# Reordering VectorE's weight-splitting work within a group of edge columns, with ScalarE's part two columns earlier

## The diff under test

In a group's 16 columns the four maxima move from columns 7, 8, 9, 10 to 7, 8, 10, 12, and the four low parts from columns 12, 13, 14, 15 to 9, 11, 13, 15. ScalarE makes the high part behind column 6 and no longer behind column 8. The operations themselves are the same.

```diff
-        INDEX_AT, MAX_AT, HIGH_AT, BASE_AT, CELLS_AT = 1, 7, 8, 11, 3
+        INDEX_AT, HIGH_AT, BASE_AT, CELLS_AT = 1, 6, 11, 3
+        MAX_AT, LOW_AT = (7, 8, 10, 12), (9, 11, 13, 15)
@@
                 def this_chunk(it, k, s):
-                    if MAX_AT <= s < MAX_AT + PIECES:
-                        chunk_max(it, k, s - MAX_AT)
+                    if s in MAX_AT:
+                        chunk_max(it, k, MAX_AT.index(s))
                     elif s == G - 3:
                         chunk_rows(it, k)
                     elif s == G - 1:
@@
                 def chunk_before(it, k, s):
                     if s in (0, 1, 2, 5):
                         {0: chunk_floor, 1: chunk_exponent, 2: chunk_scale, 5: chunk_keep}[s](it, k)
-                    elif s >= G - PIECES:
-                        chunk_low(it, k, s - (G - PIECES))
+                    elif s in LOW_AT:
+                        chunk_low(it, k, LOW_AT.index(s))
```

## The computation

```python
h = relu(layernorm(x) @ W_pool.T + b_pool)
m = h[src] * edge_weight1                       # one gathered row for each edge
neigh = segment_max(m, dst, num_segments=3125)
x = x + layernorm(x) @ W_self.T + b_self + neigh @ W_neigh.T + b_neigh
xf = layernorm(x)
w_dense = softmax_of_top2(xf @ Wg + bg)
for e in range(8):                              # W1[e]: 256x1024, W2[e]: 1024x256, float32
    hid = gelu(xf @ W1[e] + b1[e])
    x += w_dense[:, e:e+1] * (hid @ W2[e] + b2[e])
```

## Baseline

| | |
|---|---|
| median of 3 runs | 1046.52 us (1044.94 to 1046.89) |
| profiled execution | 1045.82 us, span 1044.1 us |
| VectorE busy | 677.4 us, 65% |
| ScalarE busy | 488.9 us, 47% |
| GpSimd busy | 607.0 us, 58% |
| TensorE busy | 739.7 us, 71% |

### Profiler output for the unedited kernel

The page is one execution under the profiler, slowest core; times in us unless marked ns, Lnnn a source line. Parts: engine busy times, 40 slices in busy tenths (PEclk is TensorE's granted clock), DMA queues, the critical chain, the costliest instruction groups (busy, mean ns, idle before and its releaser), DMA issues. The chain is left out here.

```text
span 1044.1 us, 17374 instructions
## 1 busy us (share of the span) xinstructions
PE 739.7 (71%) x4099; PEld 494.4 (47%) x4100; DVE 677.4 (65%) x1637; ACT 488.9 (47%) x1061; POOL 607.0 (58%) x585
## 2 busy tenths in 40 slices
PE   3935444454454777767673684399999999999994
PEld 2612222232232433433342573277777777777773
DVE  4756977977887897665764567555555555555552
ACT  2524544544544655444443243445554554555452
POOL 7777777777777777777774540134444444444431
PEclk9965555555555555555555797599999999999997
DMA  7887788788888888766775696312222222222210
GB/s 246 280 290 250 249 299 315 267 286 302 273 289 295 297 319 270 242 229 222 231 232 171 221 353 219 137 32 38 33 38 42 41 43 41 41 41 41 35 15 1
DMA packets 84747, 189.65 MB, mean 182 GB/s; under 512 B 17987, under 2 KB 48154, under 8 KB 82390
## 3 DMA queue, kind: packets, MB, share of 16 engines
q1 hardware_dynamic: 50372, 115.05, 31.3%
q0 software_dynamic: 32272, 71.54, 25.6%
q10 hardware_dynamic: 2050, 2.49, 0.8%
HBM read 105.82 MB, written 85.09 MB: 183 GB/s over the span
## 5 line engine op out<-in xcount | busy, mean ns | idle before, releaser
L641 POOL DMA_INDIRECT arena<-h_rows,arena x379 | 386.6, 1020 | 115.8 <-issue 83.5
L779 ACT ACTIVATE ps<-arena 128x256 f32<-128x256 f32 x416 | 187.6, 471 | 191.5 <-DMA arena<-h_rows,arena 155.5
L1046 DVE SCALAR_TENSOR_TENSOR arena<-arena,ps 128x256 f32<-128x256 f32 x416 | 196.8, 473 | 121.2 <-ACT ps L779 114.7
L1476 POOL DMA_INDIRECT xs<-ffn_in,q_tok x56 | 58.5, 1045 | 214.5 <-ACT xs L1559 187.5
L1653 PE MATMUL ps<-arena,xs 128*128 x1344 | 157.9, 274 | 2.2 <-DVE xs L1591 2.2
L1629 PE MATMUL ps<-arena,xs 128*128 x672 | 156.7, 384 | 0.9 <-DVE xs L1572 0.9
L1653 PEld LDWEIGHTS ps<-arena,xs 128*128 128x128 f16 x1344 | 131.2, 98 | 31.9 <-issue 7.0
L1591 DVE SCALAR_TENSOR_TENSOR xs<-ps,sh,xs 128x512 f16<-128x512 f32 x112 | 78.9, 746 | 86.4 <-ACT xs L1552 86.4
L1543 ACT ACTIVATE xs<-xs 128x512 f32<-128x512 f32 x112 | 70.6, 631 | 102.7 <-DVE xs L1582 101.3
L1483 POOL DMA_INDIRECT out_dram<-xs,q_tok x56 | 88.6, 1583 | 34.7 <-ACT xs L1559 18.7
L1629 PEld LDWEIGHTS ps<-arena,xs 128*128 128x128 f16 x672 | 66.3, 99 | 69.5 <-issue 3.9
(11 more groups left out here) (260 smaller groups left out, 1092.0 us busy)
## 6 DMA issues: line engine op xcount, KB each, us to landing
running_max<-arena SPq DMA_DIRECT2D x104, 512.0 KB
arena<-in_L_ffn_W_dram SPq DMA_DIRECT2D x16, 1024.0 KB, 6.6
w_parts<-arena SPq DMA_DIRECT2D x8, 1024.0 KB, 11.0
arena<-h_rows,arena POOLq DMA_INDIRECT x379, 4.0
arena<-w_parts SPq DMA_DIRECT2D x5, 1024.0 KB, 9.1
arena<-in_L_ffn_b_dram SPq DMA_DIRECT2D x8, 512.0 KB, 6.4
early_columns<-arena SPq DMA_DIRECT2D x4, 896.0 KB, 4.8
h_rows<-arena SPq DMA_DIRECT2D x25, 128.0 KB, 3.8
```

Source lines behind the costliest of these rows:

```text
L641: pool.indirect_dma_start(gath[:, s, :], None, h_dram, bass.IndirectOffsetOnAxis(index, 0), bounds_check=last_h, oob_is_err=False)\
L779: act.activation(scaled(g, s), gath[:, s, :], ACT.Copy, scale=col(w_e, g * G + s)).then_inc(s_scaled, 1)
L1046: dve.scalar_tensor_tensor(out=run[:, k, s, :], in0=before, scalar=col(flag, g * G + s), in1=scaled(g, s), op0=ALU.add, op1=ALU.max).then_ ...
```

## Expected

The prediction took GpSimd's gathers to bound the edge stage (502 us); with 0 us on the path of the end and possible transfer shifts either way, the sum was about -0.5 us, giving 1046.0 us, range 1042.8 to 1049.0.

## Timing with the edit

Slower: a run takes 0.89% more time than it did.

The changed kernel takes 1054.22 us (median of 4 runs, 1050.09 to 1059.72) against 1045.73 us before: a ratio of 1.0089, with a 95% interval of 1.0049 to 1.0129. It is slower by some 0.9%. The profiled execution took 1050.09 us, with a span of 1048.3 us.

What follows compares the result with a forecast made beforehand.

Steps and rivals of the forecast that it cites:

- GpSimd bounds the edge stage and hardly ever waits for a buffer: Edge stage: 379 gathers take 386.6 us plus 115.8 us idle before them, 502 us in all; it ends when GpSimd's list ends.
- The high part in column 6 changes only waits of ScalarE and VectorE, which have slack: ScalarE's 1.99 us high part moves ahead; up to 1 us a group for 16 groups, on engines already idling for rows.
- ScalarE's wait for this transpose: In the group shown, ScalarE idles 0.99 us for a transpose before the high part; this should vanish behind the copy.
- VectorE's order changes nothing on the path of the end: 0 us: Edge stage: maxima and low parts keep sizes and group, only VectorE's order changes; counted as 0 us on the end's path.
- The 8 us that gathers lose beside the weight chunks come from transfers, and could grow by half: Gathers average 1020 ns against 999 after the weight chunks, 8 us lost over 379; shifted transfers may change some either way.
- the forecast's own worst case: Weight loads and row stores fall on more gathers, stretching grows by half, 4 us, to 1050.5 us; slower by over 0.2%: 0.14.
- The half microsecond of gain in the sum: The forecast's total effect on the kernel's time, about -0.5 us, after counting 0 us on the path of the end.

## Review

### Why the prediction was wrong

The forecast was no change (1046.0 us, range 1042.8 to 1049.0), and the kernel became slower by 0.9%. The main cause: four times a group VectorE makes a piece of a low part, with both tensor operands in SBUF (0.74 us), and nearly every gather that starts on GpSimd under it is held until it ends. The new order put the last of these pieces, with a normalization right behind it, over the start of a gather in 15 of 16 groups, where before that happened once (in six more a gather started as the piece was ending and was held by the normalization alone). The gathers lost 17.85 us to this in place of 8.56. With the piece's second operand a constant read from PSUM (the high part is then not subtracted) and nothing else altered, the loss fell to 1.00 us and the changed kernel took 1038.9 us, as the kernel before did with the same alteration (1038.1 us).

- *GpSimd bounds the edge stage and hardly ever waits for a buffer.* Right. The idle time before the 379 gathers rose only from 115.8 to 117.2 us, nearly all of it before the first gather, and in seven kernels the stage was 493.3 to 493.7 us plus the time by which gathers were lengthened.
- *The high part in column 6 changes only waits of ScalarE and VectorE, which have slack.* Right. With that part of the change alone the time was 1.0006 of before (0.9985 to 1.0027). ScalarE's wait for this transpose, 0.99 us in the group forecast, fell from 16 times to 3. Other waits grew or came in its place and cost nothing either. Between 80 and 450 us, first the kernel before:

```profile
ACT arena L764 <- PE ps L1319: 16.9, 16, 2.2
ACT arena L759 <- PE ps L1325: 15.3, 23, 2.2
```

```profile
ACT arena L760 <- PE ps L1326: 45.9, 24, 2.2
...
ACT arena L749 <- DVE wsc L984: 14.6, 10, 2.8
ACT arena L765 <- PE ps L1320: 5.3, 3, 2.1
```

The wait for the transpose is L764 before and L765 after; L749 is the high part, which now waits for its scale.

- *VectorE's order changes nothing on the path of the end: 0 us.* This step failed. It took VectorE to reach GpSimd only through buffers and semaphores. VectorE held GpSimd's gathers themselves, by 9.3 us more than before (17.85 in place of 8.56). With the order alone changed the kernel took 1.0120 of before (1.0090 to 1.0149), and the semaphores showed nothing of it: the delay stands as the gathers' own busy time.
- *The 8 us that gathers lose beside the weight chunks come from transfers, and could grow by half.* The size before was right (8.56 us), the cause was not, and so neither was the bound: the loss doubled, and 1054.2 us lies above the 1050.5 us of the forecast's own worst case. It was slower as in that case, but not for its reason: weight loads and row stores had no part in it. The half microsecond of gain in the sum came from no row. All transfers stayed when the second operand went to PSUM, and the loss vanished. Every lengthened gather, 26 before and 36 in the changed kernel, starts under a low part or a normalization. The trace of the kernel before had the answer: its gather of 1.35 us starts at 268.07, under a low part that runs from 267.80 to 268.55.

The Trainium skill, page "SBUF — State Buffer", section "Who interferes with whom", says: "A DVE instruction with two SBUF inputs contends with a GpSimd instruction that reads SBUF", since its second input comes through a read interface that the two engines share. The trace agrees, for gathers that read their row numbers from SBUF: 17.85 us of lengthening with two SBUF inputs, 1.00 us with one, at nearly the same duration of the operation (740 and 735 ns). The same section of the Trainium skill names the tensor-scalar form among those that can take the shared ports. The trace agrees with this too: a gather that starts 0.1 us into a normalization (a tensor-scalar operation), with low parts that have one SBUF operand, takes 1.17 us.

Why the new order is hit and the old one was not lies in distances. A held gather ends 0.87 us behind the operation that held it, and the next starts 0.30 us later. Before, the last two pieces started 1.26 us apart, so that where the third held a gather the last was nearly over at the next start. In the change they are 1.83 us apart, and the last has just begun: that is 5 of the 15 groups. In the other 10 the second piece held a gather, and the third start behind that one fell under the last piece. With only the last piece moved from column 15 to column 14 the loss was 8.43 us and the time 0.9996 of before (0.9974 to 1.0017).

The profiled executions differ by 4.3 us (1050.09 and 1045.82) though the last gather ends 9.6 us later (572.65 and 563.07). The rest of the program does not repeat to the microsecond: from the end of the last gather to the first gather of tokens seven profiles took 100.2 to 108.9 us, and from there to the end either 375.4 to 375.6 or 378.0 to 378.1 us, with no relation to the kernel to be seen. What sets these was not looked into. The medians (8.5 us apart) carry the result.

### What to carry to other kernels

Where GpSimd issues gathers back to back, its instruction durations are part of the path: list those that are longer than the median and see which VectorE operation was running when they started. Here a VectorE operation of 0.74 us with two SBUF operands cost up to 0.59 us each time, and up to 0.90 us with a normalization right behind it. Moving the last piece from column 15 to column 14, so that starts fell behind it, gave the additional loss back. Reading one operand from PSUM took nearly all of the loss away, but only with a constant there; keeping the real high part in PSUM was not tried. Reordering work on an engine with slack was not free, as it shared something with the engine that had none.

### What the runs showed of the hardware

- A held gather ends 0.87 to 0.89 us behind the end of the operation that holds it, in the kernel before and in the changed one (147.00 and 147.87; 151.59 and 152.46), where an unheld one takes 1.00 us in all. So a start in the last 0.13 us of such an operation costs nothing, unless another one follows at once.
- A start in an operation's first moments is not always held. In the kernel before, gathers that start 0.01 and 0.03 us behind the start of a low part (at 266.77 and 306.97) take 1.00 us, and so does one that starts 0.09 us into a normalization (at 87.25).
- For a low part only the gather's start counts. A low part that begins inside a running gather neither lengthens it nor gets longer: the gather of 148.18 took 1.00 us with a low part starting in it at 148.70, and the low part took its 0.74 us. A normalization can be held by the gather: one that began 0.45 us into a running gather (542.16 and 541.70, changed kernel) took 0.64 us in place of 0.40, and the gather its 1.00.
- A held gather sets the time of the next ones, so the same collision comes back group after group: in the changed kernel the last low part began 0.25 or 0.26 us ahead of a gather's start in 8 of 16 groups.
